# Second expert layer: output products over adjacent high and low weight halves, tile by tile

**Profiler page.** The page is one execution under the profiler, slowest core; times in us unless marked ns, Lnnn a source line. Parts: engine busy times, 40 slices in busy tenths (PEclk is TensorE's granted clock), DMA queues, the critical chain, the costliest instruction groups (busy, mean ns, idle before and its releaser), DMA issues.

```text
span 1536.1 us, 27264 instructions
## 1 busy us (share of the span) xinstructions
PE 1402.7 (91%) x9777; PEld 1219.8 (79%) x9777; DVE 1030.4 (67%) x2418; ACT 897.8 (58%) x2092; POOL 654.4 (43%) x624
## 2 busy tenths in 40 slices
PE   7987899999999998789998999998729999999996
PEld 5765799999999997568776776776618998998996
DVE  2998567767777775678887887885435556555552
ACT  5775345545555552268887787788626456455452
POOL 0222344434443414455556666643434445345333
PEclk9997899999999999999999999999759999999998
DMA  5421256666655633557576587575422343234212
GB/s 170 138 83 37 64 152 179 174 163 184 175 169 168 178 98 106 100 96 132 122 141 134 100 131 143 99 123 90 123 85 55 87 108 89 47 92 97 41 22 28
DMA packets 134326, 173.59 MB, mean 113 GB/s; under 512 B 21461, under 2 KB 106272, under 8 KB 134192
## 3 DMA queue, kind: packets, MB, share of 16 engines
q1 hardware_dynamic: 106032, 119.89, 30.4%
q0 software_dynamic: 28160, 51.96, 17.7%
HBM read 107.28 MB, written 42.08 MB: 97 GB/s over the span
## 4 chain that ended last, share of the span: by engine, by line
PE 72%; DVE 9%; issue 6%; DMA 6%; ACT 3%; another core or an unknown queue 2%; POOL 2%; SPq 1%; POOLq 0%; DVEq 0%; ACTq 0%
PE banks L929 45%; PE banks L1437 5%; DMA xe<-pooled,idx 4%; PE banks L1480 4%; PE banks L1533 3%; PE banks L991 3%; PE banks L451 2%; PE banks L1493 2%; PE banks L1454 1%; PE banks L1495 1%; PE banks L1909 1%; PE banks L571 1%; DVE row_at L516 1%; PE banks L1452 1%
## 5 line engine op out<-in xcount | busy, mean ns | idle before, releaser
L929 PE MATMUL banks<-hi_x,hi_w 128*128 128x320 f32 (+1 forms) x832 | 290.7, 349 | 12.1 <-DVE hidden L964 5.2
L929 PE MATMUL banks<-lo_x,hi_w 128*128 128x320 f32 (+1 forms) x832 | 288.1, 346 | 0.0
L929 PE MATMUL banks<-hi_x,lo_w 128*128 128x320 f32 (+1 forms) x832 | 287.6, 346 | 0.0
L929 PE MATMUL banks<-hi_w,hi_h 128*128 128x256 f32 x896 | 261.1, 291 | 2.5 <-DVE X L1018 2.1
L870 POOL DMA_INDIRECT xe<-pooled,idx x160 | 159.2, 995 | 237.4 <-DVE hidden L964 104.3
L929 PE MATMUL banks<-lo_w,hi_h 128*128 128x256 f32 x896 | 253.8, 283 | 0.0
L929 PE MATMUL banks<-hi_w,lo_h 128*128 128x256 f32 x896 | 253.7, 283 | 0.0
L1894 POOL DMA_INDIRECT out<-X,tab x64 | 106.1, 1658 | 190.7 <-DVE X L1997 176.1
L1584 ACT ACTIVATE PN<-banks,smax 128x256 f32<-128x256 f32 (+1 forms) x512 | 180.0, 442 | 12.6 <-DVE smax L1690 12.6
L1410 POOL DMA_INDIRECT got<-done,slot x128 | 126.6, 989 | 133.9 <-DVE smax L1690 70.4
L929 PEld LDWEIGHTS banks<-hi_x,hi_w 128*128 128x128 f32 x832 | 159.9, 192 | 27.3 <-issue 11.0
(11 more groups left out here) (187 smaller groups left out, 2950.7 us busy)
## 6 DMA issues: line engine op xcount, KB each, us to landing
w<-in_L_ffn_w SPq DMA_DIRECT2D x96, 256.0 KB
done<-res SPq DMA_DIRECT2D x32, 640.0 KB
BIG<-in_L_ffn_W SPq DMA_DIRECT2D x16, 1024.0 KB
QS<-parts_qk SPq DMA_DIRECT2D x96, 128.0 KB
KS<-parts_qk SPq DMA_DIRECT2D x96, 128.0 KB
mask<-in_c_masks SPq DMA_DIRECT2D x16, 257.0 KB, 2.8
pooled<-XF SPq DMA_DIRECT2D x16, 256.0 KB, 3.2
WS<-in_L_cond_W SPq DMA_DIRECT2D x16, 256.0 KB
```

The source lines that it names most:

```text
L929: last = e.matmul(o, a[i], b[j], start=start and k == 0, stop=stop and k == 2, skip_group_check=True)
```

**Starting point.**

| | before |
|---|---|
| median of 3 runs | 1539.36 us (1530.76 to 1539.44) |
| the profiled execution: its own time, its span | 1537.86 us, 1536.1 us |
| TensorE matmul, weight load | 1402.7 us (91%), 1219.8 us (79%) |
| VectorE | 1030.4 us (67%) |
| ScalarE | 897.8 us (58%) |
| GpSimd | 654.4 us (43%) |
| mean granted clock of TensorE | 0.959 |

**Task.**

```python
N, capacity = 4096, 1024                      # tokens; rows per expert
exp_in = zeros((E, capacity, d)).at[e_flat, p_eff].set(flat[t_flat], mode='drop')
hmid = gelu(einsum('ecd,edf->ecf', exp_in, W1) + b1[:, None, :], approximate=False)   # f = 1024
exp_out = einsum('ecf,efd->ecd', hmid, W2) + b2[:, None, :]                           # d = 256
gate = gates[t_flat, e_flat] * kp.astype(flat.dtype)
moe = zeros((N, d)).at[t_flat].add(exp_out[e_flat, p_g] * gate[:, None])
return x + moe.reshape(Bb, Tt, d)
```

**Modification.** The weights of the output product get a buffer of their own, in which the high and the low half of a chunk lie side by side. High hidden by high and low weights is now one matmul of 512 columns, into the two halves of a PSUM bank; low hidden by high weights stays one of 256, into the first half. The tile is now the outer loop of "down" and the chunk the inner one, each tile has a bank of its own among three, and VectorE adds the bias to the first half, then the second half to that, and then multiplies by the gate, tile by tile. GpSimd scatters a tile as soon as it is weighed.

```diff
@@ -1783,7 +1783,8 @@
     tab = sb("tab", [P, E1, CAP1 // P, 2], scope=region)
     xe1 = X[:, 0:3 * NS1, :].rearrange("p (u i) d -> p u i d", u=3)
     res1 = X[:, 3 * NS1:6 * NS1, :].rearrange("p (u i) d -> p u i d", u=3)
-    hi_w1, lo_w1 = (sb(n, [P, 2, 2 * DC * F1], F32R, region) for n in ("hi_w1", "lo_w1"))
+    hi_w1, lo_w1 = (sb(n, [P, 2, DC * F1], F32R, region) for n in ("hi_w1", "lo_w1"))
+    down_w1 = sb("down_w1", [P, 2, FC, 2, D], F32R, region)
     hi_x1, lo_x1 = (sb(n, [P, 2, DC, HS], F32R, region) for n in ("hi_x1", "lo_x1"))
     hi_h1, lo_h1 = (sb(n, [P, FC, HS], F32R, region) for n in ("hi_h1", "lo_h1"))
     x1 = sb("x1", [P, 2, HS], scope=region)
@@ -1807,6 +1808,22 @@
     def xe1_in(u, i):
 
         return s_got0[i] if u == 0 else s_xe1_in[u % 3]
+
+    def down1_bank(u, i):
+
+        return 5 + (NS1 * u + i) % 3
+
+    def w1_source(n, k):
+
+        v = BIG[:, (n % 2) * N + k * WQ:(n % 2) * N + (k + 1) * WQ]
+        return v if k < NWQ // 2 else v.rearrange("p (a d) -> p a d", d=D)
+
+    def w1_piece(n, k, part):
+
+        if k < NWQ // 2:
+            return (hi_w1, lo_w1)[part][:, n % 2, k * WQ:(k + 1) * WQ]
+        f = (k - NWQ // 2) * WQ // D
+        return down_w1[:, n % 2, f:f + WQ // D, part, :]
 
     def who(u, i):
         n, h = divmod(u, NH)
@@ -1832,8 +1849,8 @@
                 yield "turn", u + 1, None
             if u + 2 < NU:
                 yield "load", u + 2, None
-            for q in range(2):
-                yield "down", u, q
+            for i in range(NS1):
+                yield "down", u, i
             if h == NH - 1 and n + 2 < E1:
                 yield "load_w1", n + 2, None
 
@@ -1851,7 +1868,7 @@
             if step == "load" and u % NH == 0:
                 n = u // NH
                 if n >= 2:
-                    e.wait_ge(s_biased, 2 * NH * (n - 1))
+                    e.wait_ge(s_biased, 2 * NS1 * NH * (n - 1))
                 e.dma_start(b2s[:, n % 2, :], io["L1_ffn_b2"][n].partition_broadcast(P)).then_inc(s_b2_in[n % 2], 16)
             elif step == "load_w1":
                 e.wait_ge(s_w1_lo, NWQ * (u - 1))
@@ -1886,14 +1903,13 @@
                                          bass.IndirectOffsetOnAxis(ap=who(u, i), axis=0)).then_inc(xe1_in(u, i), 16)
             elif step == "down":
                 n, h = divmod(u, NH)
-                for i in range(2 * d, 2 * d + 2):
-                    e.wait_ge(s_weighed, NS1 * u + i + 1)
-                    for v in range(u - 2 - h, u - h):
-                        if v >= 0 and i == 0:
-                            e.wait_ge(s_res1_out[v % 3], 16 * NS1 * (v // 3 + 1))
-                    e.indirect_dma_start(
-                        out_rows, bass.IndirectOffsetOnAxis(ap=who(u, i), axis=0), res1[:, u % 3, i, :], None,
-                        bounds_check=N - 1, oob_is_err=False, compute_op=ALU.add).then_inc(s_res1_out[u % 3], 16)
+                e.wait_ge(s_weighed, NS1 * u + d + 1)
+                for v in range(u - 2 - h, u - h):
+                    if v >= 0 and d == 0:
+                        e.wait_ge(s_res1_out[v % 3], 16 * NS1 * (v // 3 + 1))
+                e.indirect_dma_start(
+                    out_rows, bass.IndirectOffsetOnAxis(ap=who(u, d), axis=0), res1[:, u % 3, d, :], None,
+                    bounds_check=N - 1, oob_is_err=False, compute_op=ALU.add).then_inc(s_res1_out[u % 3], 16)
 
     def pe_experts1(e):
         wait_attn(e)
@@ -1922,17 +1938,19 @@
                     last = pe_product(e, PS[:, 2 + m % 3, :], [t[:, n % 2, col:col + P] for t in (hi_w1, lo_w1)],
                                       [t[:, u % 2, c, :] for t in (hi_x1, lo_x1)], c == 0, c == DC - 1)
                 last.then_inc(s_u1_ps, 1)
-            elif step == "down" and d == 0:
+            elif step == "down":
+                bank = down1_bank(u, d)
+                if NS1 * u + d >= 3:
+                    e.wait_ge(s_biased, 2 * (NS1 * u + d - 2))
                 for f in range(FC):
-                    e.wait_ge(s_h1_lo, FC * u + f + 1)
-                    for i in range(NS1):
-                        col = DC * F1 + f * D
-                        end = f == FC - 1 and i % 2 == 1
-                        last = pe_product(e, PS[:, 5 + i // 2, (i % 2) * D:(i % 2 + 1) * D],
-                                          [t[:, f, i * P:(i + 1) * P] for t in (hi_h1, lo_h1)],
-                                          [t[:, n % 2, col:col + D] for t in (hi_w1, lo_w1)], f == 0 and i % 2 == 0, end)
-                        if end:
-                            last.then_inc(s_d1_ps, 1)
+                    if d == 0:
+                        e.wait_ge(s_h1_lo, FC * u + f + 1)
+                    rows = slice(d * P, (d + 1) * P)
+                    e.matmul(PS[:, bank, :], hi_h1[:, f, rows], down_w1[:, n % 2, f, :, :], start=f == 0, stop=False,
+                             skip_group_check=True)
+                    last = e.matmul(PS[:, bank, 0:D], lo_h1[:, f, rows], down_w1[:, n % 2, f, 0, :], start=False,
+                                    stop=f == FC - 1, skip_group_check=True)
+                last.then_inc(s_d1_ps, 1)
 
     def act_experts1(e):
         wait_attn(e)
@@ -1943,8 +1961,7 @@
             if step == "split_w":
                 if d == 0:
                     e.wait_ge(s_w1_in[u % 2], 32 * (u // 2 + 1))
-                e.activation(hi_w1[:, u % 2, d * WQ:(d + 1) * WQ],
-                             BIG[:, (u % 2) * N + d * WQ:(u % 2) * N + (d + 1) * WQ], ACT.Copy).then_inc(s_w1_hi, 1)
+                e.activation(w1_piece(u, d, 0), w1_source(u, d), ACT.Copy).then_inc(s_w1_hi, 1)
             elif step == "turn":
                 for c in range(DC):
                     e.wait_ge(s_x1, DC * u + c + 1)
@@ -1968,10 +1985,9 @@
                 e.wait_ge(s_e1_in, 32)
             n, h = divmod(u, NH)
             if step == "split_w":
-                cols = slice(d * WQ, (d + 1) * WQ)
                 e.wait_ge(s_w1_hi, NWQ * u + d + 1)
-                e.tensor_tensor(lo_w1[:, u % 2, cols], BIG[:, (u % 2) * N + d * WQ:(u % 2) * N + (d + 1) * WQ],
-                                hi_w1[:, u % 2, cols].bitcast(F32), ALU.subtract).then_inc(s_w1_lo, 1)
+                e.tensor_tensor(w1_piece(u, d, 1), w1_source(u, d), w1_piece(u, d, 0).bitcast(F32),
+                                ALU.subtract).then_inc(s_w1_lo, 1)
             elif step == "turn":
                 for c in range(DC):
                     e.wait_ge(s_t1_ps, DC * u + c + 1)
@@ -1986,16 +2002,16 @@
                 e.tensor_tensor(lo_h1[:, d, :], hidden1[:, m % NHF, :], hi_h1[:, d, :].bitcast(F32),
                                 ALU.subtract).then_inc(s_h1_lo, 1)
             elif step == "down":
-                e.wait_ge(s_d1_ps, 2 * u + d + 1)
+                bank, o = down1_bank(u, d), res1[:, u % 3, d, :]
+                e.wait_ge(s_d1_ps, NS1 * u + d + 1)
                 e.wait_ge(s_b2_in[n % 2], 16 * (n // 2 + 1))
                 if u >= 3:
                     e.wait_ge(s_res1_out[u % 3], 16 * NS1 * (u // 3))
-                e.tensor_tensor(res1[:, u % 3, 2 * d:2 * d + 2, :], bank2(5 + d), wide(b2s[:, n % 2, :], 1, [P, 2, D]),
-                                ALU.add).then_inc(s_biased, 1)
-                e.wait_ge(s_biased, 2 * u + d + 1)
-                for i in range(2 * d, 2 * d + 2):
-                    e.tensor_scalar(res1[:, u % 3, i, :], res1[:, u % 3, i, :], tab[:, n, h * NS1 + i, 1:2], None,
-                                    ALU.mult).then_inc(s_weighed, 1)
+                e.tensor_tensor(o, PS[:, bank, 0:D], b2s[:, n % 2, :], ALU.add).then_inc(s_biased, 1)
+                e.wait_ge(s_biased, 2 * (NS1 * u + d) + 1)
+                e.tensor_tensor(o, o, PS[:, bank, D:2 * D], ALU.add).then_inc(s_biased, 1)
+                e.wait_ge(s_biased, 2 * (NS1 * u + d) + 2)
+                e.tensor_scalar(o, o, tab[:, n, h * NS1 + d, 1:2], None, ALU.mult).then_inc(s_weighed, 1)
 
     block = ctx.enter_context(nc.Block())
 
```

**After the run.** The kernel needs nearly the same time, 0.46% less.

| | before | after |
|---|---|---|
| median of 6 runs | 1539.4 us (1530.76 to 1540.77) | 1529.83 us (1523.66 to 1534.85) |
| ratio to before, with its 95% interval | | 0.9954 [0.9933, 0.9975] |
| the profiled execution: its own time, its span | 1537.86 us, 1536.1 us | 1530.44 us, 1528.6 us |

A forecast was written before the change was run, and what follows sets the result against it. The prediction took TensorE's stream in the second layer's expert stage as the limit: 1539.4 - 6.2 (wide products) - 5.5 (end) + 3 (waits) = 1530.7 us. It forecast 1530.5 us, range 1521 to 1538.

The forecast's parts named there:

- TensorE bounds the stage, so its stream is the path: Second layer's expert stage: the chain of waits runs almost wholly through TensorE, 22.42 us per unit without a gap.
- The wide product saves 12 ns each, 6.2 us in all: Output products on TensorE: one of 512 columns replaces two of 256, 32 times in each of 16 units.
- At the end 5.5 us are saved: Kernel's end: of four scatters behind the last product, the first at 1524.92 and last at 1530.46 us, only one remains.
- The first tile's wait for the last hidden chunk costs 0.2 us in 14 units, about 3 us: Units that also split weights: the eighth chunk is needed at 1259.07, but its low half is ready at 1259.19 us.
- VectorE's extra work costs nothing: Expert stage: added additions fall into VectorE's idle time; turned-input work ends at 1263.41, before the bank is needed about 1265.

**Why the prediction was right in the time, and where a step of it missed.**

The forecast was 1530.5 us, within 1% of the time before; the median came to 1529.83 us, with a ratio of 0.9954 [0.9933, 0.9975].

**The main cause of the gain is the end of the kernel, not the wider products.** With the change in place but the last unit's four scatters held back until all its tiles were done, the kernel took 1540.03 us, ratio 1.0005 [0.9987, 1.0023]: no gain was left outside the noise. With the kernel before changed in the last of its 16 units alone, finishing and scattering tile by tile with narrow products, it took 1534.45 us, ratio 0.9961 [0.9941, 0.998]. In the traces the stretch from the last product to the end of the span fell from 12.64 to 7.92 us; that is 4.7 of the 5.55 us by which the change shortened the way from the stage's first output product to the end.

Step by step:

- *TensorE bounds the stage, so its stream is the path.* Right in the traces. In the changed kernel with one piece of the weight split moved behind the last hidden chunk of a unit, so that this chunk came in time, the output products of 14 units became 0.34 us shorter each (11.53 to 11.19), and the stream from the stage's first output product to its last became 4.87 us shorter, which is about their sum. The whole time did not show it: 1530.18 us against 1529.83.
- *The wide product saves 12 ns each, 6.2 us in all.* Right in size. With the last chunk in time and nothing else differing, wide instead of narrow products shortened the stream by 6.06 us, from 11.59 to 11.19 us of output products in 15 of the 16 units; the medians of these two kernels were 1530.18 and 1535.64 us.
- *At the end 5.5 us are saved.* Right in mechanism, 0.8 us too large: 12.64 - 7.92 = 4.7 us. The prediction subtracted the distance from the first to the last of four scatters and left the first where it was. Before the change that first scatter came 1.5 us behind the start of the last product, since its two tiles were done ahead of the other two and needed two steps of VectorE; now the last tile needs three, of 0.44, 0.43 and 0.37 us, and its scatter starts 2.4 us behind. VectorE's two steps for the first two tiles before the change, whose last product of all started at 1523.46:

```profile
1523.06 0.69 DVE L1993 TENSOR_TENSOR X<-banks,b2s 128x512 f32<-128x512 f32 x1 [8.26 <-PE banks L929]
1523.79 0.62 DVE L1997 TENSOR_SCALAR X<-X,tab 128x256 f32<-128x256 f32 x2
```

- *The first tile's wait for the last hidden chunk costs 0.2 us in 14 units, about 3 us.* This is the step that failed: the wait was foreseen, and its size was not. The wait itself was 0.19 us, but the pace behind it was slower too: 0.353 us for a product of 512 and one of 256 columns instead of 0.347, to the end of the unit's products. With the chunk made ready earlier by that one move of a weight split, those units' output products went from 11.53 to 11.19 us, so the wait and the slower pace together had cost 4.87 us of the stream and not 3. The last unit, where the output products follow the hidden chunks directly, waits as well; the prediction had no term for it. With the chunk ready earlier in the other units it still took 11.72 us against their 11.19, so it lost about 0.5 us, to its waits and to the slower pace together.
- *VectorE's extra work costs nothing.* Right inside the units: it has 33 us more, and the trace shows no wait of TensorE for a bank, only its weight loads waiting for low halves of the hidden layer. At the very end it does cost: of the last tile's three steps the added one, 0.43 us, lies on the path behind the last product.

Put together, the wide products and the waits that the new order ran into nearly cancel. With narrow products and the chunk in time the new order alone made the stream 0.36 us longer (360.01 to 360.37), the wide products took 6.06 off, and the late chunk put 4.87 back: the stream fell to 359.18 us, 0.8 us less where 3.2 were forecast. With 4.7 us at the end the mechanism makes 5.5 us, against 8.7 forecast. The ratio says 7.1 us with an interval of 3.8 to 10.3, which holds both; the medians differ by 9.6 us, and the two profiled executions by 7.5 us, of which 2.0 lie ahead of the stage's first output product. No run shows that the part above 5.5 us comes from the change, so that the median came within 1 us of the forecast is luck, as far as the runs show.

**What to carry to other kernels.**

A loop order that finishes one tile first needs all of its inputs in the first quarter of the stage; check when the last of them is ready, and move work that is not urgent (here one piece of the next weights) behind it. Look at what stands behind the last product as a chain of its own: finishing tile by tile in the last unit alone won 4.75 us here, and the whole change 5.55, both from the stage's first output product to the end of the trace. A saving per instruction should be looked for in a unit that runs undisturbed and in one that waits, since here a wait of 0.2 us and the slower pace behind it took back 0.35 of the 0.41 us that a unit had won.

**What the runs showed of the hardware that was not expected.**

- Behind a short wait TensorE kept a slower pace. Two windows of one unit of the changed kernel, one ahead of the wait and one behind it (length, then busy us of PE, PEld, DVE, ACT, POOL, then granted clock, DMA share, GB/s):

```profile
1231.30:1233.70 2.40, 2.40 (x16) 2.08 (x14) 1.98 (x4) 1.63 (x4) 0.00 (x0) 1.00 0.08 19
1236.30:1238.30 2.00, 2.00 (x13) 1.73 (x12) 1.30 (x3) 0.63 (x1) 0.00 (x0) 1.00 0.00 0
```

  The granted clock is 1.00 in both, the 2.4 GHz level, and the second window has no transfers and less work on the other engines, yet a product of 512 and one of 256 columns take 0.353 us there and 0.346 in the first. Where the chunk came in time the slower pace was gone in all 14 units. What in TensorE keeps it slower is not settled, and a wait is not the only way into it: in the last unit the slower pace (0.355 us) begins ahead of any wait that the profile shows, and in the kernel whose chunk came in time, as in the kernel before the change, the first six products of 512 columns that follow a unit's output products run at 0.232 us instead of 0.227.

- A product costs more than its columns. At a granted clock of 1.00, the 2.4 GHz level, one of 256 columns took 119.8 ns and one of 512 took 227.5 ns, a weight load with each. The 256 further columns took 107.7 ns, 0.42 ns each, which is one cycle of 2.4 GHz; at that rate 256 columns make some 107 of the 119.8 ns, and some 13 ns of each product are not columns. The Trainium skill, on its page "TensorE: Matmul & The Clock Gate", section "Back-to-back issue gap", gives N / 2.4 + 2.5 ns for isolated matmuls and says that in a stream of weight loads and matmuls both set the distance. An estimate from that 2.5 ns would make the wide product worth 512 x 2.5 ns = 1.3 us here; the runs show 6.06 us, so the measured distances decide.
